# Operand addresses from registers in a feed-forward's matmuls, at 512, 256 and 128 columns

## Chip, cores and metric

The kernel runs on all 8 cores of one Trainium2 chip. Each core takes half of one of four sequences as its own 2048 tokens; there is no traffic between cores. The metric is the device time of the slowest core in microseconds (us).

## The reference

With `xn = layernorm(x)` for x of 4 x 4096 x 1024, the result is the sum of x, a linear-attention block on xn, and a mixture of 8 experts on xn. The part that matters here is the dense feed-forward inside the attention block:

```python
x = x + linear_attention(x, Wq, bq, Wk, bk, Wv, bv, Wo, bo)
x = layer_norm(x, g1, beta1)
y = jax.nn.relu(x @ W1 + b1) @ W2 + b2      # 1024 -> 4096 -> 1024
return layer_norm(x + y, g2, beta2)
```

## The kernel before

Everything is kept transposed: features on the 128 partitions, tokens along the columns. The phases run one after the other with a barrier between: A (layer norm, keys and values), MOE (the experts), B1 (queries and attention output), LN1, B2 (the dense feed-forward), LN2 and B4 (output). Each engine has its own instruction list, written out by hand; `em` appends an instruction, `wait` a wait on a semaphore (recorded under L244, the body of `wait`), `inc` makes the last instruction raise a semaphore. Every engine works its list in order.

The change is in B2, `emit_b2`. Its input `c_bf` holds 8 feature blocks (k) of 2048 tokens in bf16. The 4096 hidden features are worked in NGRP = 4 groups gg of GH = 8 blocks of 128. For each group:

- The hidden block, called h0 to h3 here after gg: for each of 8 blocks i, GpSimd's queue loads 128 x 1024 weights into one of two slots of `w1s`; for each of 4 token tiles tt of 512 columns, TensorE accumulates 8 matmuls (k) into PSUM bank tt (L1196); ScalarE applies the bias and ReLU into `h_b2` (L1204).
- The output block, y0 to y3: for each of 8 output blocks, weights go into a slot of `w2s`; for each of 4 token tiles, 8 matmuls (j) accumulate into bank 4 + tt (L1217); VectorE adds the bank to `x1_sb` (L1230, L1234).

So each of the eight blocks has 32 "groups of matmuls", one for each pair of weight slice and token tile, and 8 matmuls of 512 columns in each. Ahead of a group TensorE's list has its waits: for ScalarE's read of the bank or of all of `h_b2`, for VectorE's add, and at tt = 0 for the weights. Each matmul of the program is a weight load and a matmul on the chip, with both operand addresses constant. The weights' DMA into a slot waits for the last matmul that read it (L292 issues it).

Ahead of the first phase GpSimd's queue loads the constants; the last of them is `nwc_sb`, and TensorE, VectorE and ScalarE wait for all of them.

Of the kernel before, what the change touches and what calls it, by code (L numbers as in the profile page):

```python
# [7 lines left out]
BF16 = mybir.dt.bfloat16  # L8
I32 = mybir.dt.int32
AF = mybir.ActivationFunctionType  # L10
OP = mybir.AluOpType
# [3 lines left out]
KC = 8  # L15
NPAIR = 8
L = 4096
TOWN = 2048
# [5 lines left out]
GH = 8  # L24
# [6 lines left out]
SBUF_TOP = 229344  # L31
# [37 lines left out]
class KB:  # L69
# [37 lines left out]
    def _decl_dram(self):  # L107
        nc = self.nc
        dt = lambda n, s: nc.dram_tensor(n, s, F32, kind="ExternalInput").ap()
        self.xs = dt("xs", [L, D])  # L110
        self.wq_pk = dt("wq_pk", [KC, 128, D])
        self.wo_pk = dt("wo_pk", [KC, 128, D])
        self.wk_nat = dt("wk_nat", [D, D])
        self.wv_nat = dt("wv_nat", [D, D])
        self.w1_pk = dt("w1_pk", [FFC, 128, D])
        self.w2_pk = dt("w2_pk", [NGRP, KC, 128, GH * 128])
        self.ew1_pk = dt("ew1_pk", [NEXP, FFC, 128, D])
        self.ew2_pk = dt("ew2_pk", [NEXP, NGRP, KC, 128, GH * 128])
        self.bq_pp = dt("bq_pp", [128, KC])
        self.bo_pp = dt("bo_pp", [128, KC])  # L120
        self.g1_pp = dt("g1_pp", [128, KC])
        self.be1_pp = dt("be1_pp", [128, KC])
        self.g2_pp = dt("g2_pp", [128, KC])
        self.be2_pp = dt("be2_pp", [128, KC])
        self.b2a_pp = dt("b2a_pp", [128, KC])
        self.b1_pp = dt("b1_pp", [128, FFC])
        self.eb1_pp = dt("eb1_pp", [128, NEXP * FFC])
        self.bk_row = dt("bk_row", [1, D])
        self.bv_row = dt("bv_row", [1, D])
        self.eb2_rows = dt("eb2_rows", [NEXP, D])  # L130
        self.ident_c = dt("ident_c", [128, 128])
        self.onescol_c = dt("onescol_c", [128, 1])
        self.onesrow_c = dt("onesrow_c", [1, 128])
        self.e2_c = dt("e2_c", [16, NPAIR * 128])
        self.mkc_c = dt("mkc_c", [NEXP, 2])
        self.nwc_c = dt("nwc_c", [128, 2])
        self.ecol_c = dt("ecol_c", [NEXP, 1])
        self.out = nc.dram_tensor("out", [TOWN, D], F32, kind="ExternalOutput").ap()
        self.dbg = {}
        for name, shape in (("xnbf", [128, KC * TOWN]), ("msb", [128, NPAIR * 128]),  # L140
                            ("ksbd", [128, NPAIR * 16]), ("wrow", [NEXP, TOWN]),
                            ("accm", [128, KC * TOWN]), ("x1n", [128, KC * TOWN]),
                            ("accf", [128, KC * TOWN]), ("hall", [128, NGOWN]),
                            ("ktm", [128, 2 * D]), ("mstat", [128, NGOWN]),
                            ("rstat", [128, NGOWN]), ("x1_pre", [128, KC * TOWN]),
                            ("qsb", [128, KC * TOWN]), ("cbf", [128, KC * TOWN])):
            if name in self.debug:
                self.dbg[name] = nc.dram_tensor(
                    "dbg_" + name, shape, F32, kind="ExternalOutput").ap()
# [10 lines left out]
    def _decl_sbuf(self):  # L160
        sb = self._sb
# [11 lines left out]
        XB = 131072  # L173
        self.xnbf = sb("xnbf", [128, KC * TOWN], BF16, XB, 163840)
        self.xnfm = sb("xnfm", [128, KC * 1024], F32, XB, 163840)
        self.c_bf = sb("c_bf", [128, KC * TOWN], BF16, XB, 163840)
        TR = 163840
        self.xtm_a = sb("xtm_a", [128, 2 * D], F32, TR, 196608)
        self.ktm = sb("ktm", [128, 2 * D], BF16, TR + 8192, 196608)
# [15 lines left out]
        self.ln_s1 = sb("ln_s1", [1, 512], F32, TR + 24576, 196608)  # L195
        self.ln_s2 = sb("ln_s2", [1, 512], F32, TR + 26624, 196608)
        self.ln_s3 = sb("ln_s3", [1, 512], F32, TR + 28672, 196608)
        self.h_b2 = sb("h_b2", [128, GH * TOWN], BF16, TR, 196608)
        self.xtm_b4 = sb("xtm_b4", [128, 4 * D], F32, TR, 196608)
        self.otm_b4 = sb("otm_b4", [128, 4 * D], F32, TR + 16384, 196608)  # L200
        ST = 196608
        self.w1s = sb("w1s", [128, 2 * KC * 128], BF16, ST, 204800)
        self.w2s = sb("w2s", [128, 2 * GH * 128], BF16, ST + 4096, 204800)
        self.zbfb = sb("zbfb", [16, 512], BF16, ST + 4096, 204800)
        self.zb = sb("zb", [128, 2 * 512], BF16, ST + 5120, 204800)
        self.xt_b1 = sb("xt_b1", [128, 512], F32, ST + 6144, 204800)
# [20 lines left out]
        SZ = SM + 6656  # L227
# [5 lines left out]
        self.ecol_sb = sb("ecol_sb", [NEXP, 1], F32, SZ + 800)  # L233
        self.mkc_sb = sb("mkc_sb", [NEXP, 2], F32, SZ + 832)
        self.nwc_sb = sb("nwc_sb", [128, 2], F32, SM + 6592)
        assert SZ + 1024 <= SBUF_TOP - self.base, (SZ + 1024, SBUF_TOP - self.base)

    def em(self, e, fn):
        self.L[e].append(fn)
# [109 lines left out]
    def emit_aux(self):  # L349
        d = self.dma  # L350
        for k in range(KC):
            d("G", self.wk_sb[:, k * D:(k + 1) * D],
              self.wk_nat[k * 128:(k + 1) * 128, :], self.s_aux)
            d("G", self.wv_sb[:, k * D:(k + 1) * D],
              self.wv_nat[k * 128:(k + 1) * 128, :], self.s_aux)
        d("G", self.kvbias[0:1, 0:D], self.bk_row, self.s_aux)
        d("G", self.kvbias[0:1, D:2 * D], self.bv_row, self.s_aux)
        for dst, src in ((self.ident, self.ident_c), (self.onescol_bf, self.onescol_c),
                         (self.onesrow_bf, self.onesrow_c), (self.onesrow_f, self.onesrow_c),
                         (self.bq_sb, self.bq_pp), (self.bo_sb, self.bo_pp),  # L360
                         (self.g1_sb, self.g1_pp), (self.be1_sb, self.be1_pp),
                         (self.g2_sb, self.g2_pp), (self.be2_sb, self.be2_pp),
                         (self.b2a_sb, self.b2a_pp), (self.b1_sb, self.b1_pp),
                         (self.eb1_sb, self.eb1_pp), (self.ecol_sb, self.ecol_c),
                         (self.e2_sb, self.e2_c), (self.mkc_sb, self.mkc_c),
                         (self.nwc_sb, self.nwc_c)):
            d("G", dst[:], src, self.s_aux)
        self.aux_tgt = self.s_aux.n
        for e in "TVS":
            self.wait(e, self.s_aux, self.aux_tgt)  # L370
        self.em("V", lambda v: v.memset(self.m_sb[:], 0.0))
        self.em("V", lambda v: v.memset(self.ksbd[:], 0.0))
        self.inc("V", self.s_ve, 1)
# [804 lines left out]

    def emit_b2(self):
        ps = self.ps  # L1180
        hprev_tt = [0] * 4
        hlast_tt = [0] * 4
        mmY_tt = [0] * 4
        yadd_tt = [0] * 4
        for gg in range(NGRP):
            for i in range(GH):
                n = gg * GH + i
                slot, wv = self.w1_load(self.w1_pk[n])
                self.wait("T", self.s_w1[slot], wv)
                mmH_tt = [0] * 4  # L1190
                for tt in range(4):
                    self.wait("T", self.s_sc, hprev_tt[tt])
                    if i == 0:
                        self.wait("T", self.s_mm, mmY_tt[tt])
                    for k in range(KC):
                        self.em("T", lambda t, k=k, tt=tt, slot=slot: t.matmul(  # L1196
                            ps[tt][:], self.w1t(slot, k),
                            self.c_bf[:, k * TOWN + tt * 512:k * TOWN + (tt + 1) * 512],
                            start=(k == 0), stop=(k == KC - 1)))
                    mmH_tt[tt] = self.inc("T", self.s_mm, 1)  # L1200
                self.w1_ev.append((self.s_mm, mmH_tt[3]))
                for tt in range(4):
                    self.wait("S", self.s_mm, mmH_tt[tt])
                    self.em("S", lambda s, tt=tt, i=i, n=n: s.activation(  # L1204
                        self.h_b2[:, i * TOWN + tt * 512:i * TOWN + (tt + 1) * 512],
                        ps[tt][:], AF.Relu, bias=self.b1_sb[:, n:n + 1]))
                    hprev_tt[tt] = self.inc("S", self.s_sc, 1)
                hlast_tt = list(hprev_tt)
            for dout in range(KC):
                slot, wv = self.w2_load(self.w2_pk[gg, dout])  # L1210
                self.wait("T", self.s_w2[slot], wv)
                mmYc = [0] * 4
                for tt in range(4):
                    self.wait("T", self.s_sc, hlast_tt[tt])
                    self.wait("T", self.s_ve, yadd_tt[tt])
                    for j in range(GH):
                        self.em("T", lambda t, j=j, tt=tt, slot=slot: t.matmul(  # L1217
                            ps[4 + tt][:], self.w2t(slot, j),
                            self.h_b2[:, j * TOWN + tt * 512:j * TOWN + (tt + 1) * 512],
                            start=(j == 0), stop=(j == GH - 1)))  # L1220
                    mmYc[tt] = self.inc("T", self.s_mm, 1)
                self.w2_ev.append((self.s_mm, mmYc[3]))
                if dout == KC - 1:
# [138 lines left out]
def host_pack(inputs):  # L1362
# [25 lines left out]
        "e2_c": make_e2(),  # L1388
        "ecol_c": np.arange(NEXP, dtype=np.float32).reshape(NEXP, 1),
        "mkc_c": np.tile(np.array([[1.0, -7.0]], np.float32), (NEXP, 1)),  # L1390
        "nwc_c": np.tile(np.array([[-0.5, 1.5]], np.float32), (128, 1)),
    }
    return {k: np.ascontiguousarray(v) for k, v in shared.items()}
# [25 lines left out]
```

How the kernel before makes its waits and increments, by code:

```python
    def wait(self, e, sem, val):  # L242
        if val > 0:
            self.L[e].append(lambda x, s=sem.h, v=val: x.wait_ge(s, v))
            self.meta[e].append(("wait", sem.name, val))
# [4 lines left out]
        def fn(x, prev=prev, s=sem.h, n=n):  # L250
            prev(x).then_inc(s, n)
```

## Time and profile before

| what | us |
|---|---|
| median of 3 timed runs | 5573.26 (5572.04 to 5573.68) |
| span of the profiled execution, slowest core (core 5) | 5571.1 |
| spans of the 8 cores | 5563.2 to 5571.1 |
| TensorE matmuls busy | 4834.6 |
| dense feed-forward, first to last matmul | 4929.46 to 5373.0 |

The span runs from the first to the last recorded instruction of a core; the timed runs hold a little more around it, 2.2 us by the median. A matmul's recorded duration overlaps that of the next, so the distance between starts is read for its price. Instructions that an engine's sequencer works itself, such as waits and register moves, are marked with a q behind the engine's name and count as no busy time; TensorE's sequencer stands under PEldq.

### The profile page before, as it was taken

Reading aid. Unit: us, or ns where it says so; the run is one execution under the profiler, and the core shown is the slowest. Engines: PE = TensorE matmul, PEld = TensorE weight load, DVE = VectorE, ACT = ScalarE, POOL = GpSimd, SP = SyncE. Lnnn points to the kernel's source line nnn. Section 1 sums busy time; section 2 is a strip of 40 time slices with the busy share of each in tenths; the row PEclk is TensorE's granted clock in tenths of the full one; section 3 lists DMA queues with packets and bytes.
Section 4 is the critical chain, followed back from the end, with each engine's and each line's share of the span. In section 5 each row is a group of like instructions: output and inputs, shape, how many; then the busy total and the mean of one; then the engine's idle time right before and its main releaser. Section 6 shows DMA issues by size and latency. Waiting matters only on the chain.

```text
span 5571.1 us, 56564 instructions; the slowest of 8 cores (5563.2 to 5571.1 us)
## 1 busy us (share of the span) xinstructions
PE 4834.6 (87%) x21673; PEld 2132.1 (38%) x21673; DVE 1710.5 (31%) x3210; ACT 1154.4 (21%) x2204; POOL 352.8 (6%) x676
## 2 busy tenths in 40 slices
PE   4777599999999999999999999999999744469973
PEld 2333234444444444444444444444444211124422
DVE  3454322222222222222222222222222322422136
ACT  3444211111111111111111111111111111321221
POOL 1000000000000000000000000000000000000000
PEclk8777799999999999999999999999999856679975
DMA  3000022222222222222222222222221212012213
GB/s 58 31 31 31 14 36 38 36 37 40 39 35 38 38 35 38 38 36 37 38 38 37 38 38 35 38 38 37 36 39 30 34 38 46 12 25 40 37 21 121
DMA packets 105431, 209.45 MB, mean 38 GB/s; under 512 B 12832, under 2 KB 12976, under 8 KB 105168
## 3 DMA queue, kind: packets, MB, share of 16 engines
q0 software_dynamic: 93360, 172.23, 20.1%
q1 hardware_dynamic: 11808, 33.60, 1.8%
q8 instruction: 178, 2.92, 0.2%
q14 instruction: 85, 0.70, 0.0%
HBM read 361.06 MB, written 8.39 MB: 66 GB/s over the span
## 4 chain that ended last, share of the span: by engine, by line
PE 81%; DVE 7%; ACT 5%; issue 3%; DMA 3%; POOL 0%; DVEq 0%; ACTq 0%; SPq 0%; POOLq 0%
PE ps L785 32%; PE ps L823 32%; PE ps L1196 4%; PE ps L1217 4%; PE ps L481 3%; DMA xt_b<-xs 2%; PE ps L829 1%; PE ps L461 1%; PE ps L1016 1%; DVE ln_t L1148 1%; DVE acc L847 1%; DVE scol L417 1%; PE ps L995 1%; ACT xtm_a L439 1%; DMA xtm_b<-xs 1%
## 5 line engine op out<-in xcount | busy, mean ns | idle before, releaser
L785 PE MATMUL ps<-xnbf,w1s 128*128 128x512 bf16 x8192 | 1827.3, 382 | 53.7 <-DVE wb L770 32.4
L785 PEld LDWEIGHTS ps<-xnbf,w1s 128*128 128x128 bf16 x8192 | 799.8, 98 | 1047.9 <-issue 107.9
L823 PE MATMUL ps<-h_hi,w2s 128*128 128x512 bf16 x4096 | 923.5, 384 | 22.5 <-DVE acc L847 22.5
L823 PE MATMUL ps<-h_lo,w2s 128*128 128x512 bf16 x4096 | 904.9, 379 | 0.0
L847 DVE TENSOR_TENSOR acc<-acc,ps 128x512 f32<-128x512 f32 x992 | 615.4, 683 | 834.3 <-PE ps L823 532.5
L795 ACT ACTIVATE h_lo<-ps,eb_sb 128x512 bf16<-128x512 f32 x512 | 310.7, 690 | 1551.2 <-PE ps L785 1551.2
L795 ACT ACTIVATE h_hi<-ps,eb_sb 128x512 bf16<-128x512 f32 x512 | 310.7, 690 | 1460.9 <-PE ps L785 1460.9
L823 PEld LDWEIGHTS ps<-h_hi,w2s 128*128 128x128 bf16 x4096 | 404.8, 99 | 521.6 <-issue 51.4
L823 PEld LDWEIGHTS ps<-h_lo,w2s 128*128 128x128 bf16 x4096 | 400.9, 98 | 483.2
L803 DVE TENSOR_TENSOR h_lo<-h_lo,wb 128x512 bf16<-128x512 bf16 x512 | 183.4, 420 | 950.9 <-ACT h_lo L795 950.9
L803 DVE TENSOR_TENSOR h_hi<-h_hi,wb 128x512 bf16<-128x512 bf16 x512 | 183.3, 420 | 898.8 <-ACT h_hi L795 898.8
L292 POOL DMA_DIRECT2D w2s<-ew_pk x256 | 135.1, 528 | 1736.4 <-PE ps L823 1187.3
L292 POOL DMA_DIRECT2D w1s<-ew_pk x256 | 135.3, 529 | 1694.8 <-PE ps L785 1694.8
L1196 PE MATMUL ps<-c_bf,w1s 128*128 128x512 bf16 x1024 | 223.0, 381 | 22.1 <-DMA w1s<-w_pk 22.1
L1217 PE MATMUL ps<-h_b,w2s 128*128 128x512 bf16 x1024 | 221.7, 379 | 0.0
L1196 PEld LDWEIGHTS ps<-c_bf,w1s 128*128 128x128 bf16 x1024 | 100.5, 98 | 145.2 <-issue 25.5
L1204 ACT ACTIVATE h_b<-ps,b_sb 128x512 bf16<-128x512 f32 x128 | 88.2, 689 | 305.3 <-PE ps L1196 305.3
L1234 DVE TENSOR_TENSOR x_sb<-x_sb,ps 128x512 f32<-128x512 f32 x96 | 66.1, 688 | 265.4 <-PE ps L1217 265.4
L1217 PEld LDWEIGHTS ps<-h_b,w2s 128*128 128x128 bf16 x1024 | 100.2, 98 | 120.8
L461 PE MATMUL ps<-ident,xtm_a 128*128 128x128 f32 x256 | 58.7, 372 | 100.9 <-ACT xn L444 62.4
L995 PE MATMUL ps<-ident,xt_b 128*128 128x128 f32 x128 | 34.8, 427 | 119.6 <-DVE xt_b L987 119.6
L511 DVE TENSOR_SCALAR elu_a<-ps 128x512 f32<-128x512 f32 x64 | 41.2, 686 | 240.3 <-PE ps L485 240.3
(186 smaller groups left out, 2301.2 us busy)
## 6 DMA issues: line engine op xcount, KB each, us to landing
w1s<-ew_pk POOLq DMA_DIRECT2D x256, 256.0 KB, 3.6
w2s<-ew_pk POOLq DMA_DIRECT2D x256, 256.0 KB, 3.6
xtm_a<-xs SPq DMA_DIRECT2D x32, 512.0 KB, 3.4
xt_b<-xs SPq DMA_DIRECT2D x32, 256.0 KB, 2.7
w1s<-w_pk POOLq DMA_DIRECT2D x32, 256.0 KB, 3.7
w2s<-w_pk POOLq DMA_DIRECT2D x32, 256.0 KB, 3.7
xtm_b<-xs POOLq DMA_DIRECT2D x16, 512.0 KB, 10.4
out<-otm_b SPq DMA_DIRECT2D x16, 512.0 KB, 9.0
```

The costliest lines, as they stand in the source:

```text
L292: self.em(e, lambda x, o=out, i=in_: x.dma_start(out=o, in_=i))
L461: self.em("T", lambda t, xt=xt, c=c, j=j: t.transpose(ps[4][:, j * 128:(j + 1) * 128], xt[:, c * 128:(c + 1) * 128], self.ident[:]))
L481: self.em("T", lambda t, k=k, hh=hh, lh=lhs(k, g): t.matmul(ps[hh][:], lh, self.wk_sb[:, k * D + hh * 512:k * D + (hh + 1) * 512], start=( ...
L785: self.em("T", lambda t, k=k, tt=tt, slot=slot: t.matmul(ps[tt][:], self.w1t(slot, k), self.xnbf[:, k * TOWN + tt * 512:k * TOWN + (tt + 1 ...
L795: self.em("S", lambda s, tt=tt, i=i, hreg=hreg, e=e, n=n: s.activation(hreg[:, i * TOWN + tt * 512:i * TOWN + (tt + 1) * 512], ps[tt][:], ...
L803: self.em("V", lambda v, tt=tt, i=i, hreg=hreg, e=e: v.tensor_mul(hreg[:, i * TOWN + tt * 512:i * TOWN + (tt + 1) * 512], hreg[:, i * TOWN ...
L823: self.em("T", lambda t, j=j, tt=tt, slot=slot, hreg=hreg, lp=last_plain: t.matmul(ps[4 + tt][:], self.w2t(slot, j), hreg[:, j * TOWN + tt ...
L847: self.em("V", lambda v, dst=dst, tt=tt: v.tensor_add(dst, dst, ps[4 + tt][:]))
L995: self.em("T", lambda t, xt=xt, cc=cc, pb=pb: t.transpose(ps[pb][:, cc * 128:(cc + 1) * 128], xt[:, cc * 128:(cc + 1) * 128], self.ident[:]))
L1196: self.em("T", lambda t, k=k, tt=tt, slot=slot: t.matmul(ps[tt][:], self.w1t(slot, k), self.c_bf[:, k * TOWN + tt * 512:k * TOWN + (tt + 1 ...
L1204: self.em("S", lambda s, tt=tt, i=i, n=n: s.activation(self.h_b2[:, i * TOWN + tt * 512:i * TOWN + (tt + 1) * 512], ps[tt][:], AF.Relu, bi ...
L1217: self.em("T", lambda t, j=j, tt=tt, slot=slot: t.matmul(ps[4 + tt][:], self.w2t(slot, j), self.h_b2[:, j * TOWN + tt * 512:j * TOWN + (tt ...
```

## The change

B2's groups of matmuls are put into two functions, `h_group` and `y_group`. At the start of B2 TensorE loads four offsets (0, 512, 1024, 1536) from a small table `off_c`, which one more constant load brings to `off_sb`, into registers. In each group `fresh` copies two of them into new registers, and `address` computes an operand's address from one by register arithmetic, so that the weight load or matmul takes its address from a register. The offsets give the same addresses as before. Which operand does so, and how many columns a matmul has, differs by gg:

| gg | hidden: weights / moving / columns | output: weights / moving / columns |
|---|---|---|
| 0 | register / register / 512 | constant / register / 512 |
| 1 | register / register / 256 | register / constant / 512 |
| 2 | constant / register / 256 | register / register / 512 |
| 3 | register / constant / 128 | register / constant / 256 |

With fewer columns a group has 16 or 32 matmuls in place of 8, each with its own weight load; the results are the same sums. `c_bf`, `h_b2`, `w1s` and `w2s` are declared 128 columns longer, so that the registers' stated bounds fit; nothing is written there.

```diff
+        self.off_c = nc.dram_tensor("off_c", [1, 32], I32, kind="ExternalInput").ap()
...
+        self.off_sb = sb("off_sb", [1, 32], I32, SZ + 1024)
...
-                         (self.nwc_sb, self.nwc_c)):
+                         (self.nwc_sb, self.nwc_c), (self.off_sb, self.off_c)):
...
         ps = self.ps
+        nc = self.nc
         hprev_tt = [0] * 4
         hlast_tt = [0] * 4
         mmY_tt = [0] * 4
         yadd_tt = [0] * 4
+        wide = (512, 512, 256, 128)
+        off = {}
+        held = []
+        serial = [0]
+
+        def setup(t):
+            for n, c in (("z", 0), ("t1", 4), ("t2", 8), ("t3", 12)):
+                off[n] = t.alloc_register(name="off_" + n)
+                t.load(off[n], self.off_sb[0:1, c:c + 1])
+            return t.nop()
+
+        self.em("T", setup)
+
+        def fresh(t, n, top):
+            serial[0] += 1
+            reg = t.alloc_register(name="at%d" % serial[0])
+            t.reg_alu(reg, off[n], 0, OP.add)
+            held.append(reg)
+            return t.snap(reg, donate=True, min_val=0, max_val=top)
+
+        def address(t, kind, v, tensor, width):
+            cache = t.get_value_cache()
+            ap = tensor[:, bass.ds(v, width)]
+            t.lower_ap(ap, for_matmul_weights=(kind == "w"))
+            base = tensor.manual_sbuf_range[0] + (254 if kind == "w" else 0)
+            for part in (v, v * 2):
+                reg = cache.lower(part)
+                if all(reg != o for o in held):
+                    t.free_register(reg)
+            held.append(cache.lower(v * 2 + base))
+            return ap
+
+        def give_back(t):
+            for reg in held:
+                t.free_register(reg)
+            held.clear()
+
+        def h_group(t, gg, tt, slot):
+            N = (512, 256, 256, 128)[gg]
+            lhs = [self.w1t(slot, k) for k in range(KC)]
+            z = fresh(t, "z", 128)
+            c = fresh(t, ("z", "t1", "t2", "t3")[tt], max(tt, 1) * 512)
+            if gg != 2:
+                lhs = [address(t, "w", z + (slot * 1024 + k * 128), self.w1s, 128) for k in range(KC)]
+            for q in range(0, 512, N):
+                for k in range(KC):
+                    rh = self.c_bf[:, k * TOWN + tt * 512 + q:k * TOWN + tt * 512 + q + N]
+                    if gg != 3:
+                        rh = address(t, "m", c + (k * TOWN + q), self.c_bf, N)
+                    r = t.matmul(ps[tt][:, q:q + N], lhs[k], rh, start=(k == 0), stop=(k == KC - 1))
+            give_back(t)
+            return r
+
+        def y_group(t, gg, tt, slot):
+            z = fresh(t, "z", 128)
+            c = fresh(t, ("z", "t1", "t2", "t3")[tt], max(tt, 1) * 512)
+            sts = [self.w2t(slot, j) for j in range(GH)]
+            mvs = [self.h_b2[:, j * TOWN + tt * 512:j * TOWN + (tt + 1) * 512] for j in range(GH)]
+            N = 256 if gg == 3 else 512
+            if gg in (1, 2, 3):
+                sts = [address(t, "w", z + (slot * 1024 + j * 128), self.w2s, 128) for j in range(GH)]
+            for q in range(0, 512, N):
+                for j in range(GH):
+                    if gg in (0, 2) and q == 0:
+                        mvs[j] = address(t, "m", c + j * TOWN, self.h_b2, 512)
+                    r = t.matmul(ps[4 + tt][:, q:q + N], sts[j], mvs[j][:, q:q + N],
+                                 start=(j == 0), stop=(j == GH - 1))
+            give_back(t)
+            return r
+
         for gg in range(NGRP):
             for i in range(GH):
                 n = gg * GH + i
@@ -1192,11 +1265,7 @@
                     self.wait("T", self.s_sc, hprev_tt[tt])
                     if i == 0:
                         self.wait("T", self.s_mm, mmY_tt[tt])
-                    for k in range(KC):
-                        self.em("T", lambda t, k=k, tt=tt, slot=slot: t.matmul(
-                            ps[tt][:], self.w1t(slot, k),
-                            self.c_bf[:, k * TOWN + tt * 512:k * TOWN + (tt + 1) * 512],
-                            start=(k == 0), stop=(k == KC - 1)))
+                    self.em("T", lambda t, gg=gg, tt=tt, slot=slot: h_group(t, gg, tt, slot))
                     mmH_tt[tt] = self.inc("T", self.s_mm, 1)
                 self.w1_ev.append((self.s_mm, mmH_tt[3]))
                 for tt in range(4):
@@ -1213,11 +1282,7 @@
                 for tt in range(4):
                     self.wait("T", self.s_sc, hlast_tt[tt])
                     self.wait("T", self.s_ve, yadd_tt[tt])
-                    for j in range(GH):
-                        self.em("T", lambda t, j=j, tt=tt, slot=slot: t.matmul(
-                            ps[4 + tt][:], self.w2t(slot, j),
-                            self.h_b2[:, j * TOWN + tt * 512:j * TOWN + (tt + 1) * 512],
-                            start=(j == 0), stop=(j == GH - 1)))
+                    self.em("T", lambda t, gg=gg, tt=tt, slot=slot: y_group(t, gg, tt, slot))
                     mmYc[tt] = self.inc("T", self.s_mm, 1)
                 self.w2_ev.append((self.s_mm, mmYc[3]))
                 if dout == KC - 1:
...
+        "off_c": (np.arange(32, dtype=np.int32) * 128).reshape(1, 32),
```

## Rows read from the trace of the kernel before

**Rows 1.** The page: busy time by engine, and chain shares.

```profile
PE 4834.6 (87%) x21673; PEld 2132.1 (38%) x21673; DVE 1710.5 (31%) x3210; ACT 1154.4 (21%) x2204; POOL 352.8 (6%) x676
...
PE 81%; DVE 7%; ACT 5%; issue 3%; DMA 3%; POOL 0%; DVEq 0%; ACTq 0%; SPq 0%; POOLq 0%
```

**Rows 2.** Chain in order of time over the stage: start us, us, what.

```profile
4925.62 3.70 DMA w1s<-w_pk
4929.46 56.80 PE ps L1196 x256
4986.25 55.25 PE ps L1217 x256
...
5317.77 55.27 PE ps L1217 x256
```

**Rows 3.** Stretches of the stage: busy us (count) by engine, clock, DMA share, GB/s.

```profile
4929.40:5041.50 112.10, 112.04 (x513) 50.56 (x514) 23.27 (x31) 22.05 (x32) 8.45 (x16) 0.99 0.25 39
...
5262.50:5373.00 110.50, 110.50 (x513) 49.90 (x510) 22.02 (x32) 22.14 (x33) 7.51 (x15) 1.00 0.22 34
```

**Rows 4.** Waits in the stage: us in total, times, longest us.

```profile
ACT h_b L1204 <- PE ps L1196: 305.3, 128, 56.3
DVE x_sb L1234 <- PE ps L1217: 264.4, 95, 56.3
POOL w2s L292 <- PE ps L1217: 202.7, 24, 19.1
POOL w1s L292 <- PE ps L1196: 196.4, 24, 19.1
DVE x_sb L1230 <- PE ps L1217: 94.4, 32, 64.1
```

**Rows 5.** Timeline before a group boundary, ScalarE and VectorE: start us, us.

```profile
5096.86 0.69 ACT L1204 ACTIVATE h_b<-ps,b_sb 128x512 bf16<-128x512 f32 x1 [1.04 <-PE ps L1196]
...
5098.66 0.69 DVE L1234 TENSOR_TENSOR x_sb<-x_sb,ps 128x512 f32<-128x512 f32 x1 [56.23 <-PE ps L1217]
```

**Rows 6.** TensorE at that boundary: matmuls, weight loads, the queue's waits (source L244).

```profile
5101.13 0.81 PE L1217 MATMUL ps<-h_b,w2s 128*128 128x512 bf16 x3
...
5101.13 0.31 PEld L1217 LDWEIGHTS ps<-h_b,w2s 128*128 128x128 bf16 x2
...
5101.56 0.10 PEld L1217 LDWEIGHTS ps<-h_b,w2s 128*128 128x128 bf16 x1
...
L244 PEldq EVENT_SEMAPHORE  x2: 51/51/51, 5101.4 to 5101.5; - x2
```

**Rows 7.** Source L80, the program's start: duration ns min/median/max, first and last start us.

```profile
L80 SPq MOVE  x5: 29/29/42, 0.0 to 0.2; - x5
L80 DVEq MOVE  x5: 36/36/44, 0.1 to 0.4; - x5
L80 ACTq MOVE  x5: 29/29/35, 0.1 to 0.4; - x5
L80 POOLq MOVE  x5: 29/29/35, 0.2 to 0.4; - x5
L80 PEldq MOVE  x5: 29/29/33, 0.3 to 0.7; - x5
```

**Rows 8.** Timeline of TensorE in a burst of small matmuls.

```profile
349.27 0.22 PE L554 MATMUL ps<-vtm,ktm 128*128 128x128 bf16 x1 [1.73 <-DVE vtm L540]
349.33 0.17 PE L557 MATMUL ps<-onescol_bf,ktm 128*128 128x1 bf16 x1
349.35 0.22 PE L554 MATMUL ps<-vtm,ktm 128*128 128x128 bf16 x1
...
349.84 0.22 PE L554 MATMUL ps<-vtm,ktm 128*128 128x128 bf16 x1
349.89 0.17 PE L557 MATMUL ps<-onescol_bf,ktm 128*128 128x1 bf16 x1
```

**Rows 9.** Two stretches of the attention stage, columns as in rows 3.

```profile
4470.00:4500.00 30.00, 19.16 (x76) 7.39 (x75) 16.43 (x21) 6.69 (x10) 2.11 (x4) 0.84 0.24 36
4500.00:4530.00 30.00, 12.21 (x28) 3.77 (x28) 7.78 (x12) 7.03 (x20) 0.00 (x0) 0.50 0.12 35
```

**Rows 10.** GpSimd's last constant loads, and who waited for them.

```profile
18.83 0.73 POOL L292 DMA_DIRECT2D mkc_sb<-mkc_c  x1
19.33 0.80 POOL L292 DMA_DIRECT2D nwc_sb<-nwc_c  x1
...
DVE m_sb L371 <- DMA nwc_sb<-nwc_c: 37.9, 1, 37.9
```

**Rows 11.** Timeline of the stage's start, all engines.

```profile
4924.81 0.21 ACT L300 ACTIVATE dum<-dum 128x2 uint32<-128x2 uint32 x1
4925.62 1.06 POOL L292 DMA_DIRECT2D w1s<-w_pk  x2 [153.49 <-ACT dum L300]
4929.43 0.14 PEld L1196 LDWEIGHTS ps<-c_bf,w1s 128*128 128x128 bf16 x2 [23.61 <-issue]
4929.46 0.59 PE L1196 MATMUL ps<-c_bf,w1s 128*128 128x512 bf16 x1 [22.07 <-DMA w1s<-w_pk]
```

More of the change, by code:

```diff
@@ L175, in _decl_sbuf @@
         self.xnfm = sb("xnfm", [128, KC * 1024], F32, XB, 163840)
-        self.c_bf = sb("c_bf", [128, KC * TOWN], BF16, XB, 163840)
+        self.c_bf = sb("c_bf", [128, KC * TOWN + 128], BF16, XB)
         TR = 163840
@@ L197, in _decl_sbuf @@
         self.ln_s3 = sb("ln_s3", [1, 512], F32, TR + 28672, 196608)
-        self.h_b2 = sb("h_b2", [128, GH * TOWN], BF16, TR, 196608)
+        self.h_b2 = sb("h_b2", [128, GH * TOWN + 128], BF16, TR)
         self.xtm_b4 = sb("xtm_b4", [128, 4 * D], F32, TR, 196608)
@@ L201, in _decl_sbuf @@
         ST = 196608
-        self.w1s = sb("w1s", [128, 2 * KC * 128], BF16, ST, 204800)
-        self.w2s = sb("w2s", [128, 2 * GH * 128], BF16, ST + 4096, 204800)
+        self.w1s = sb("w1s", [128, 2 * KC * 128 + 128], BF16, ST, 204800)
+        self.w2s = sb("w2s", [128, 2 * GH * 128 + 128], BF16, ST + 4096)
         self.zbfb = sb("zbfb", [16, 512], BF16, ST + 4096, 204800)
@@ L235, in _decl_sbuf @@
         self.nwc_sb = sb("nwc_sb", [128, 2], F32, SM + 6592)
-        assert SZ + 1024 <= SBUF_TOP - self.base, (SZ + 1024, SBUF_TOP - self.base)
+        self.off_sb = sb("off_sb", [1, 32], I32, SZ + 1024)
+        assert SZ + 1024 + 128 <= SBUF_TOP - self.base, (SZ + 1024, SBUF_TOP - self.base)
     def em(self, e, fn):
```

## The prediction

> **What bounds the kernel now.** I read the page's head first: TensorE is busy 87% of the span and carries 81% of the chain that ended last [rows 1]. The change touches one stage, the dense feed-forward, so the next view is the chain in order of time over that stage. It is eight blocks of 256 matmuls, one hidden (L1196) and one output (L1217) block for each of four groups gg, and nothing else: 4929.46 to 5373.04 us, 443.6 us [rows 2]. A block after the first takes 55.25 us, or 215.8 ns for each 512-column matmul, at a granted clock of 1.00, which is 2.4 GHz [rows 2, 3]; 512 columns at 2.4 GHz are 213.3 ns, so the array streams almost without a break. The matmul rows show 379 to 381 ns for one because matmuls overlap; the spacing counts, not the duration. ScalarE and VectorE wait for TensorE 305 and 359 us of this stage [rows 4]: they have slack. TensorE's sequencer was never late. The question is whether that stays so.
>
> Two rows about the sequencer decide it. First, order. Between two groups of eight matmuls the code has two semaphore waits; both results were ready by 5097.55 us, when the last hidden activation ended and VectorE had stood idle for 56 us [rows 5]. Yet the waits ran at 5101.4 and 5101.5 us, behind the weight load of 5101.35 and ahead of the matmul of 5101.56 us to which it belongs [rows 6]. So the sequencer was not a group ahead, but about one matmul: a sequencer instruction is reached when the weight load ahead of it has gone. Second, speed. Five register moves on TensorE's queue at the program's start take 29 ns each but start over 0.4 us, 100 ns apart [rows 7]. The two waits also start 0.1 us apart at 51 ns each [rows 6]; a move 22 ns shorter would come each 80 ns. By contrast weight loads and matmuls go out fast: eight pairs of a 128-column and a one-column matmul start every 81 ns, four instructions each, so 20 ns an instruction or 40 ns for a load with its matmul [rows 8].
>
> **The change, part by part.** The group functions issue `fresh` twice (2 register instructions) and `address` once for each register-held operand. An address is written as v, 2v and 2v plus the base: I count three instructions. Eight addresses cost 24. Weight addresses are all computed ahead of a group's first matmul; moving addresses stand just before their matmul. So a group of 512 output columns, 32 per block, has:
> h0 50 register instructions and 8 matmuls; y0 26 and 8; h1 74 and 16; y1 26 and 8; h2 50 and 16; y2 50 and 8; h3 26 and 32; y3 26 and 16. Together 328 x 32 = 10,496, and 1,536 more matmuls with their weight loads.
>
> No row prices a register addition. I take 85 ns, between the 80 and 100 of rows 6 and 7, since the move is the nearest instruction. Bounds: 29 ns (the move's own duration, no gap) and 105 ns (two waits). A matmul is priced by spacing: 216 ns for 512 columns, 56 ns for 128 (from 349.27 to 349.33 us [rows 8]), 109 ns for 256 (estimate: 106.7 ns at 2.4 GHz and the same 2.5 ns as 215.8 shows over 213.3).
>
> Where each matmul has its own address, the sequencer needs 3 x 85 + 40 = 295 ns for it, over 216, so it sets the pace and the array time is hidden. Such a group costs two waits (210) plus its register instructions plus 40 per matmul. Where only weight addresses are computed, 26 x 85 = 2210 ns pass before the first load, and only the matmul in flight and the one pending cover them (two spacings less 40 ns); then the array runs as now. For 32 groups each:
> h0 210+4250+320 = 4780 ns, 153.0 us; y0 210+2210+320 = 2740, 87.7; h1 210+6290+640 = 7140, 228.5; y1 210+2210+1727-390 = 3757, 120.2; h2 210+4250+640 = 5100, 163.2; y2 as h0, 153.0; h3 210+2210+1792-70 = 4142, 132.5; y3 210+2210+1744-180 = 3984, 127.5. Sum 1165.6 us against 443.6 now: **+722 us**.
>
> A rule of the Trainium skill speaks against this order: TensorE: Matmul & The Clock Gate, in the section on the 16 sub-arrays, gives TensorE's queue as 64 deep. With a queue that deep the 2210 ns would overlap the group before. The waits of rows 6 don't show such a lead. By the rule the sum would be that of the first rival below.
>
> The clock. In the attention stage, where TensorE works in bursts with gaps between, one stretch of 30 us was granted 0.84 and the next 0.50, which is 1.2 GHz throughout [rows 9]. The changed stage has gaps of 2 us in each group; I take 0.67, midway, as a mean of the two levels. That is 321 ns for 512 columns, 82 for 128, 162 for 256. Only array-bound blocks feel it, less the two spacings that cover the next prologue: y1 6 x 105 ns, h3 30 x 26, y3 14 x 53, times 32: **+69 us**. The bounds are 0 (the clock stays up, as now [rows 3]) and, at 1.2 GHz throughout, where the 295 ns of an addressed 512-column matmul no longer hide 427, about +197.
>
> A register-addressed load or matmul may leave the sequencer more slowly than a constant one. There are 4,608 (of a group's instructions 16, 8, 32, 8, 16, 16, 32, 16 in the order above, times 32). The nearest rows are the same instructions at 20 ns [rows 8], so 0; the upper bound is a wait's 0.1 us [rows 6], +80 ns each, about +320 us because y1 and part of y3 hide theirs. The same page says in its section on what happens when a matmul is issued that TensorE's sequencer needs about 62 ns for a matmul where it handles it in microcode. By that price, 42 ns more each, an estimate would be at most +194 us; rows 8 show that constant addresses don't pay it here.
>
> Small parts. The table of offsets adds one DMA on GpSimd's queue behind nwc_sb, whose landing VectorE and the rest await until 37.9 us; issues there stand 0.50 us apart [rows 10]: +0.5 us (0 to 1). The four register loads come after the stage's barrier. TensorE then waits anyway from about 4925.0 us for the first weights, issued 4925.62 and used 4929.46 [rows 11]: 0, and what exceeds 4.4 us if they are slow. No row shows a register load; each at a whole weight transfer's 3.7 us [rows 2] would expose 10 us. The larger buffers add no instruction. Weight prefetches on GpSimd's queue wait for TensorE 399 us [rows 4], so they follow it; ScalarE and VectorE only wait longer.
>
> **Sum.** 722 + 69 + 0.5 = +791.5. The profiled execution spans 5571.1 us; the median of the timed runs is 5573.26, 2.2 us around it. 5573.3 + 791.5 = **6365 us**. I call 0.2% (11 us) the least that tells a change from none here.
>
> **Rivals.**
> Deep queue: register instructions run ahead of the array. Then each block takes the larger of sequencer and array time: y1 falls to 210+2210+320 = 2740 ns, h3 to 3700, y3 to 3060; that takes 76 us off the 722, and without array-bound blocks the clock term goes: 5573.3 + 646.5 = 6220 us. For it: a register instruction is not a wait; the Trainium skill's queue depth, named above, would allow it. Against it: the order in rows 6. Chance 0.08.
> Cheap instructions: 29 to 65 ns each, because the spacing of rows 7 belongs to the start of the program. At 55 ns a 512-column address costs 205 ns, under 216; the same sum gives +400, and with the clock term +469: 6042 us. At 29 ns it is +178: 5751. For it: the other engines' moves start 50 to 75 ns apart [rows 7]. Chance 0.24.
> Slow register-addressed loads and matmuls: up to 80 ns more each, 6365 + 320 = 6685 us. For it: their address must be read first; nothing in the trace speaks against it. Chance 0.20.
> Not slower: an address folds into one instruction, at no more than 29 ns, and the queue is deep. Then h1 needs 210 + 26 x 29 + 640 = 1604 ns, less than 16 x 109 = 1744, and what is left is mainly the small matmuls' overhead, the extra 2.5 ns and h3's dispatch: about +4 us, 5577 us, within 0.2%. It decides only while sequencer time stays under 1.73 us a group. Against it: rows 6 and 7 both. Chance 0.03, 0.01 of it faster.
> My forecast, serial at 70 to 105 ns, has the remaining 0.45.
>
> **Range and chances.** The cheap rival at 55 ns with the covered prologues gives about 5965 at the lower side, the slow one 6685 at the upper, where the full clock term adds another 130 at most; the extreme corners, 5751 and beyond 6750, I leave out with the folded case. 5900 to 6750. Slower 0.97, same 0.02, faster 0.01.
>
> **What would show each step.** Some 10,500 register instructions on TensorE's queue and 3,584 matmuls in the stage; start spacing of register instructions near 85 ns. TensorE's idle time in the stage ended by "issue", not by a semaphore. Blocks in the order h1 longest (about 229 us), then h2, h0 and y2, and y0 shortest (88); y0 against y1, which have the same register count in other places, tells serial prologues (y1 longer by a third) from a deep queue (equal). Granted clock between 0.5 and 1.0. Stages before and after unchanged. I am wrong if an address is not three instructions, if the register addition is far from 85 ns, or if a register-addressed matmul has a price of its own; the sum scales with the first two almost in proportion.

## The result and the profile after

The changed kernel takes 6256.31 us against 5573.26, a ratio of 1.1227 with a 95% interval of [1.1194, 1.1259]. (The median of its three timed runs is 6495.98; in the two longer ones the cores of one die show a lower granted clock, and the comparison leaves them out.) The profiled execution took 6256.31 us and spans 6254.8 on its slowest core, core 0. The forecast was 6365.

The page's head, with the rows that answer to [rows 1], and the two matmul lines of the changed stage (busy us, mean ns of one, idle time before them and what ended most of it):

```profile
PE 5189.2 (83%) x23209; PEld 2248.9 (36%) x23209; DVE 1710.5 (27%) x3210; ACT 1150.7 (18%) x2204; POOL 353.3 (6%) x677
...
PE 78%; issue 8%; DVE 7%; ACT 5%; DMA 3%; POOL 0%; DVEq 0%; ACTq 0%; SPq 0%; POOLq 0%
...
L1237 PE MATMUL ps<-c_bf,w1s 128*128 (+1 forms) x2304 | 490.3, 320 | 221.4 <-issue 215.6
...
L1253 PE MATMUL ps<-h_b,w2s 128*128 (+2 forms) x1280 | 307.5, 368 | 133.3 <-issue 132.6
```

There are 1,536 more matmuls, as counted. VectorE, ScalarE and GpSimd do what they did; the "issue" share of the chain went from 3% to 8%. Of the 354.7 us for which TensorE stands idle ahead of these matmuls, 348.2 end by "issue": no semaphore or transfer released it; its own sequencer was late. Idle time is half of the loss. The other half stands as busy time: the matmuls of the stage are busy for 797.8 us, where before it was 444.7, since matmuls that come one by one overlap less, and in four blocks the granted clock is lower.

The waits of the stage, which answer to [rows 4] (us in total, times, longest):

```profile
ACT h_b L1273 <- PE ps L1237: 955.2, 128, 171.7
DVE x_sb L1299 <- PE ps L1253: 807.4, 95, 250.2
POOL w1s L294 <- PE ps L1237: 592.9, 24, 55.7
```

ScalarE, VectorE and GpSimd's queue wait about three times as long for TensorE as before; nothing else became late.

The stage's eight blocks, as windows from h0 to y3 (start:end, length, busy us and count of PE, PEld, DVE, ACT and POOL, granted clock, DMA share, GB/s); before, each took 55.3 to 56.8 us at a clock of 0.99 to 1.00 [rows 2, 3]:

```profile
4929.50:5090.00 160.50, 100.62 (x256) 28.14 (x257) 0.00 (x0) 21.30 (x31) 4.22 (x8) 0.73 0.08 14
5090.00:5184.00 94.00, 82.47 (x257) 24.47 (x256) 24.02 (x32) 0.69 (x1) 4.22 (x8) 0.99 0.14 23
5184.00:5428.80 244.80, 163.47 (x513) 53.56 (x514) 0.00 (x0) 21.98 (x32) 4.22 (x8) 0.50 0.06 10
5428.80:5516.70 87.90, 61.59 (x256) 23.20 (x257) 21.33 (x31) 0.00 (x0) 4.23 (x8) 0.98 0.16 25
5516.70:5689.10 172.40, 162.14 (x514) 53.29 (x512) 0.69 (x1) 21.98 (x32) 4.23 (x8) 0.51 0.08 13
5689.10:5855.20 166.10, 102.27 (x257) 28.57 (x258) 22.02 (x32) 0.00 (x0) 4.22 (x8) 0.71 0.09 14
5855.20:5966.40 111.20, 63.89 (x1024) 59.15 (x1025) 0.00 (x0) 22.07 (x33) 4.23 (x8) 0.98 0.12 20
5966.40:6056.90 90.50, 60.98 (x512) 47.79 (x512) 21.33 (x31) 0.00 (x0) 3.28 (x7) 1.00 0.12 19
```

Together 1127.4 us, where before had 443.6: 683.8 more, and the whole kernel took 683.05 more. All of the loss is here. The forecast had 153.0, 87.7, 228.5, 120.2, 163.2, 153.0, 132.5 and 127.5. Five blocks are longer than that by 52.4 us together; y1, h3 and y3 are shorter by 90.6.

Two rows answer to [rows 7], the register instructions by source line (L1204 is in `fresh`, L1211 in `address`; duration ns min/median/max, first and last start us):

```profile
L1204 PEldq ALU_OP  x512: 32/32/42, 4926.9 to 6052.6; - x171
...
L1211 PEldq ALU_OP  x9728: 32/36/37, 4927.1 to 6054.9; - x199
```

They are 10,240, not the 10,496 counted: where the offset is zero (a row of eight addresses has one, the weights' in one slot of two) an address takes two instructions, not three.

### The profile page after: what moved, and what is told of

The parts are those of the page before. It is cut to its first block, busy times and chain, and to the rows that moved or that the text cites. A ratio compares the mean times of both kernels' runs of the same rounds, so it can differ in the third digit from the quotient of the medians.

```text
span 6254.8 us, 69882 instructions; the slowest of 8 cores (6245.8 to 6254.8 us)
## 1 busy us (share of the span) xinstructions
PE 5189.2 (83%) x23209; PEld 2248.9 (36%) x23209; DVE 1710.5 (27%) x3210; ACT 1150.7 (18%) x2204; POOL 353.3 (6%) x677
## 4 chain that ended last, share of the span: by engine, by line
PE 78%; issue 8%; DVE 7%; ACT 5%; DMA 3%; POOL 0%; DVEq 0%; ACTq 0%; SPq 0%; POOLq 0%
PE ps L787 29%; PE ps L825 29%; PE ps L1237 8%; PE ps L1253 5%; PE ps L483 3%; DMA xt_b<-xs 1%; PE ps L831 1%; PE ps L463 1%; DVE ln_t L1150 1%; PE ps L1018 1%; DVE acc L849 1%; DVE scol L419 1%; PE ps L997 1%; ACT xtm_a L441 1%; DMA xtm_b<-xs 1%
## 5 line engine op out<-in xcount | busy, mean ns | idle before, releaser
L1237 PE MATMUL ps<-c_bf,w1s 128*128 (+1 forms) x2304 | 490.3, 320 | 221.4 <-issue 215.6
L1253 PE MATMUL ps<-h_b,w2s 128*128 (+2 forms) x1280 | 307.5, 368 | 133.3 <-issue 132.6
L1237 PEld LDWEIGHTS ps<-c_bf,w1s 128*128 (+1 forms) x2304 | 194.1, 103 | 518.8 <-issue 518.4
L1273 ACT ACTIVATE h_b<-ps,b_sb 128x512 bf16<-128x512 f32 x128 | 87.9, 687 | 955.2 <-PE ps L1237 955.2
L1253 PEld LDWEIGHTS ps<-h_b,w2s 128*128 (+1 forms) x1280 | 124.1, 100 | 316.5 <-issue 289.0
```

Of the source, the lines that this page charges most:

```text
L1237: r = t.matmul(ps[tt][:, q:q + N], lhs[k], rh, start=(k == 0), stop=(k == KC - 1))
L1253: r = t.matmul(ps[4 + tt][:, q:q + N], sts[j], mvs[j][:, q:q + N], start=(j == 0), stop=(j == GH - 1))
L1273: self.em("S", lambda s, tt=tt, i=i, n=n: s.activation(self.h_b2[:, i * TOWN + tt * 512:i * TOWN + (tt + 1) * 512], ps[tt][:], AF.Relu, bi ...
```

## The experiments

Two theories stood after the result. By the deep lead, a register instruction has a plain price, and the sequencer works far enough ahead that it overlaps the array. By the serial theory the sequencer is about one matmul ahead, as the prediction had it. Beside both stood the question whether a register-addressed load or matmul costs anything of its own. Where no ratio is given, a version's shortest time stands beside the shortest of the kernel before in the same set.

**The widths alone.** All addresses constant, the same numbers of columns:

```diff
-                lhs = [address(t, "w", z + (slot * 1024 + k * 128), self.w1s, 128) for k in range(KC)]
...
-                    if gg != 3:
-                        rh = address(t, "m", c + (k * TOWN + q), self.c_bf, N)
-                    r = t.matmul(ps[tt][:, q:q + N], lhs[k], rh, start=(k == 0), stop=(k == KC - 1))
+                    r = t.matmul(ps[tt][:, q:q + N], self.w1t(slot, k), rh, start=(k == 0), stop=(k == KC - 1))
```

> Constant addresses, the changed kernel's column counts (512, 256, 128), no register instruction in any group. If the register instructions are the whole cost: only the spacing of the small matmuls remains, 16 x 109 ns against 1727 in h1, h2 and y3 and 32 x 56 in h3, which is +0.7, +0.7, +0.7 and +2.1 us: about +4 us, 5577 us, within 0.2% of before. If a weight load does not hide under a 128-column matmul (81 ns a matmul in place of 56): h3 alone +28 us, 5600 us or more, and h3 visibly longer than its neighbours.

5582.14 against 5573.42 us. Its blocks y2, h3 and y3 as windows:

```profile
5214.72:5269.76 55.04, 54.78 (x251) 24.95 (x256) 21.32 (x31) 0.69 (x1) 4.25 (x8) 1.00 0.25 39
5269.76:5326.93 57.17, 57.17 (x1025) 57.17 (x1024) 0.69 (x1) 21.33 (x31) 4.25 (x8) 1.00 0.25 39
5326.93:5382.72 55.79, 55.79 (x515) 50.00 (x512) 21.32 (x31) 0.78 (x2) 3.29 (x7) 1.00 0.19 30
```

1,024 pairs of a weight load and a 128-column matmul take 57.17 us, 55.8 ns a pair: four times the instructions cost 2 us. The new widths are not where the time went.

**The arithmetic alone.** Every register instruction of the change stays, but the addresses used are constant:

```diff
-                lhs = [address(t, "w", z + (slot * 1024 + k * 128), self.w1s, 128) for k in range(KC)]
+                [address(t, "w", z + (slot * 1024 + k * 128), self.w1s, 128) for k in range(KC)]
...
-                        rh = address(t, "m", c + (k * TOWN + q), self.c_bf, N)
+                        address(t, "m", c + (k * TOWN + q), self.c_bf, N)
```

> All 10,240 register instructions of the changed kernel in their places, but every load and matmul has a constant address. If the register instructions alone set the pace: the changed kernel's time again, 6257 us within 1%. If register-addressed loads and matmuls have a share, it is missing here: at 20 to 40 ns for each of 4,608, 6070 to 6165 us.

6258.84 us, the changed kernel's time. Its h0, y0, h1, y1 and h3:

```profile
4931.96:5092.23 160.27, 102.96 (x256) 28.91 (x257) 0.00 (x0) 21.35 (x31) 4.22 (x8) 0.67 0.09 14
5092.23:5186.54 94.31, 82.83 (x257) 24.58 (x257) 24.02 (x32) 0.69 (x1) 4.22 (x8) 0.99 0.15 23
5186.54:5431.26 244.72, 163.39 (x513) 53.30 (x513) 0.00 (x0) 22.04 (x32) 4.23 (x8) 0.50 0.06 9
5431.26:5519.25 87.99, 61.98 (x256) 23.40 (x257) 21.32 (x31) 0.00 (x0) 4.22 (x8) 0.98 0.17 25
...
5857.71:5968.18 110.47, 62.30 (x1025) 57.67 (x1026) 0.00 (x0) 22.14 (x33) 4.23 (x8) 1.00 0.14 21
```

They agree with the change's to 0.7 us. The instructions that compute the addresses cost all of it; using a register's address costs nothing that can be measured here.

**Register addresses, computed once.** The opposite cut: the addresses are computed at the stage's start and held, and the loads and matmuls take them from registers as in the change. The first version:

```diff
+                kept["w1", m // 8, m % 8] = address(t, "w", z + m * 128, self.w1s, 128)
+                kept["w2", m // 8, m % 8] = address(t, "w", z + m * 128, self.w2s, 128)
...
+                    lh = self.w1t(slot, k) if gg == 2 else kept["w1", slot, k]
```

> As the changed kernel in widths and in which operand takes its address from a register, but all addresses are computed once (93 register instructions at the stage's start) and held, so a moving operand with a register address always reads the first columns of its block and not those of its token tile. If a register-addressed load or matmul costs the sequencer no more than a constant one: width_only plus 93 x 94 ns, 5573 + 4 + 9 = 5586 us. If each costs up to 0.1 us: h3 32 x 120 ns = 3840 against 1792 (+66 us), h1 16 x 200 (+46), others some us: 5700 us or more.

5587.78 us, ratio 1.0008 [0.9972, 1.0044]. Here the two weight tensors share intermediate registers, so some held addresses may not be the ones meant. The second version gives each tensor a copy of its own (`copy_of`). Neither gives the feed-forward's results: one held address serves all token tiles, so a register-addressed moving operand reads the first columns of its block throughout, in the second version always of `c_bf`. The instructions and their sizes are those of the change:

```diff
+            rz, z1 = copy_of(t, "z", 128)
+            held.append(rz)
+            for m in range(16):
+                kept["w1", m // 8, m & 7] = address(t, "w", z1 + m * 128, self.w1s, 128)
+            drop(t, rz)
```

> held_addresses once more, with 40 held addresses: as the changed kernel in widths and in which operand is register-addressed, 120 register instructions in all, but a register-addressed moving operand always reads the first columns of a block of c_bf (in y0 and y2 too, where it should read h_b2). If register addressing is free for loads and matmuls: the time of width_only plus 120 x 94 ns = 11 us at the stage's start, 5588 us, with every block at its array time (55 to 58 us). If each costs up to 0.1 us: 5700 us or more, h3 the longest block.

5592.3 us against 5574.7. Its y2, h3 and y3, to be held against those of the widths alone:

```profile
5225.11:5280.15 55.04, 54.78 (x251) 24.95 (x256) 21.34 (x31) 0.69 (x1) 4.22 (x8) 1.00 0.25 39
5280.15:5337.32 57.17, 57.17 (x1025) 57.17 (x1024) 0.69 (x1) 21.30 (x31) 4.23 (x8) 1.00 0.24 39
5337.32:5393.10 55.78, 55.78 (x514) 50.00 (x512) 21.34 (x31) 0.78 (x2) 3.28 (x7) 1.00 0.19 30
```

To the hundredth of a microsecond the same blocks, with register addresses and without. The stage only starts some 11 us later, for 120 register instructions ahead of its first matmul, where nothing covers them (120 by 94 ns are 11.3 us).

**Only the weights held.** Moving addresses are computed as in the change, and 5,472 of the 10,240 register instructions are left:

```diff
-                lhs = [address(t, "w", z + (slot * 1024 + k * 128), self.w1s, 128) for k in range(KC)]
+            if gg != 3:
+                c = fresh(t, ("z", "t1", "t2", "t3")[tt], max(tt, 1) * 512)
...
+                    lh = self.w1t(slot, k) if gg == 2 else kept["w1", slot, k]
```

> The changed kernel with its 32 weight addresses computed once and held in registers; the moving addresses are computed as before, 5,472 register instructions in all. By the total of the sequencer's time: h0 88, y0 91, h1 170, y1 55 (array), h2 170, y2 92, h3 57 (array), y3 56 (array) = 779 us against 443.6, and 9 us at the start: 5917 us. If the price hung on the register-addressed weight loads themselves, which all stay, it would remain near 6257 us.

Fastest run 5902.1 us, ratio 1.0588 [1.0563, 1.0614]. Its h0, h1, y1 and y3:

```profile
4941.02:5026.09 85.07, 81.17 (x250) 24.57 (x255) 0.00 (x0) 21.38 (x32) 4.24 (x8) 0.98 0.16 26
...
5115.16:5283.17 168.01, 163.24 (x512) 53.33 (x514) 0.68 (x1) 21.55 (x32) 4.25 (x8) 0.51 0.08 13
5283.17:5339.23 56.06, 55.80 (x251) 25.20 (x256) 21.33 (x31) 0.44 (x1) 4.25 (x8) 0.98 0.25 38
...
5650.10:5705.89 55.79, 55.79 (x515) 50.01 (x512) 21.32 (x31) 0.78 (x2) 3.29 (x7) 1.00 0.21 30
```

A block whose addresses are all held or constant (y1, y3) is back at 56 us; one that still computes them pays by their number. No version that was run beats the kernel before: the less of the arithmetic is left, the nearer it comes.

**A dose of register instructions.** 512-column matmuls with constant addresses as before the change, and n additions ahead of each group; the result of the additions is not used:

```diff
+        def adds(t):
+            reg = t.alloc_register(name="dose%d" % serial[0])
+            serial[0] += 1
+            for _ in range(10):
+                t.reg_alu(reg, off["z"], 0, OP.add)
+            t.free_register(reg)
```

> The kernel before (512 columns, constant addresses) with 10 register additions ahead of each of the 256 groups. If the sequencer runs a group or more ahead of the array, a group's 10 x 93 + 2 x 106 + 8 x 20 = 1300 ns lie under its 1727 ns of array time: no change, 5573 to 5576 us. If it is only about one matmul ahead: 930 + 212 - 390 = 752 ns a group are exposed, +190 us, 5765 us.

5576.38 us against 5573.42: 2,560 additions, some 96 ns apart or 246 us of sequencer time, are hidden. A window of 200 us in the stage shows TensorE busy throughout:

```profile
5000.00:5200.00 200.00, 199.05 (x908) 90.23 (x925) 42.29 (x59) 38.80 (x57) 16.38 (x31) 1.00 0.25 38
```

The serial theory (190 us more) falls with this run. With 24 a group:

> The kernel before with 24 register additions ahead of each of the 256 groups. If the sequencer runs ahead and only its total counts: a hidden group takes 24 x 94 + 133 (1.25 waits) + 8 x 17 = 2525 ns and an output group 24 x 94 + 239 (2.25 waits) + 8 x 17 = 2631 ns in place of 1727, 660 us against 443.6 for the stage: +216 us, 5790 us. If it is only one matmul ahead, the additions stand in the open beside the 1727 ns: +520 us, 6095 us.

Fastest run 5778.9 us, ratio 1.0374 [1.0354, 1.0394], near the deep lead's 5790 and far from the serial theory's 520 us more. The matmul lines and the additions in 5 us:

```profile
L1235 PE MATMUL ps<-c_bf,w1s 128*128 128x512 bf16 x1024 | 242.9, 380 | 97.5 <-issue 97.5
L1243 PE MATMUL ps<-h_b,w2s 128*128 128x512 bf16 x1024 | 241.5, 378 | 87.9 <-issue 87.9
...
L1229 PEldq ALU_OP  x50: 32/32/32, 5005.0 to 5010.0; - x50
```

Now "issue" ends nearly all of the idle time, as in the change.

**The same 24, three ahead of each matmul:**

```diff
             for k in range(KC):
+                adds(t)
                 r = t.matmul(ps[tt][:], self.w1t(slot, k),
```

> The same 24 additions a group, three ahead of each matmul. If only the total of the sequencer's time counts, but each change between register instructions and a load with its matmul costs some 30 ns more (as blocks y0 and y1 of the changed kernel suggest, 94.0 and 88.0 us): 61 us more than dose24, about 5850 us. If place does not matter at all: the same as dose24. If a serial lead of one matmul ruled, this form would be the cheaper one by far, since 3 x 94 + 40 = 322 ns a matmul gives 2.8 us a group against 3.8.

5815.83 us, 37 more than in one piece: over 2,048 matmuls 18 ns each, not the 30 expected. A pair that stands between register instructions costs the sequencer more than one that follows another pair.

**How far ahead: bursts.** The same mean dose of 12 a group, given in bursts: 24 ahead of every second group, 48 of every fourth, 96 of every eighth.

```diff
+            turn[0] += 1
+            if turn[0] % 8 != 1:
+                return
...
+            for _ in range(96):
+                t.reg_alu(reg, off["z"], 0, OP.add)
```

> The kernel before with 24 register additions ahead of every second group, 12 a group on average, so that the sequencer's total stays under the array's. A burst takes 24 x 94 = 2256 ns and its group's waits. If a full queue holds the sequencer about 3.9 us ahead of the array: hidden, 5573 to 5577 us. If the lead is one group of 8 matmuls (1.73 us): some 700 ns open 128 times, +95 us. If it is one matmul: about 2 us open each, +260 us.

5576.25 us against 5572.82: hidden, but for some 3 us.

> The same average in bursts of 48 ahead of every fourth group (those of token tile 0). A burst takes 4512 ns and about 260 ns of waits and first dispatch. With a lead of 3.9 us: some 0.9 to 1.1 us open 64 times, +65 us, 5638 us. With an unlimited queue: no change. With a lead of one group: +190 us.

Fastest run 5653.95 us, ratio 1.0132 [1.0071, 1.0193]. Matmuls in the stage, in the profiled execution of 5682.54 us (start, us, count, idle time before):

```profile
5104.15 7.07 PE L1240 MATMUL ps<-c_bf,w1s 128*128 128x512 bf16 x32 [0.79 <-issue]
5112.28 7.07 PE L1240 MATMUL ps<-c_bf,w1s 128*128 128x512 bf16 x32 [1.07 <-issue]
```

Four groups run without a break, then a gap. 48 additions 97 ns apart with two waits are 4.87 us; the gaps are mostly 0.7 to 1.4, so 3.5 to 4.2 us were covered.

> The same average in bursts of 96 ahead of every eighth group. A burst takes 9024 ns and about 260 ns of waits and first dispatch. With a lead of 3.9 us: 5.4 us open 32 times, +175 us, 5748 us. With an unlimited queue: no change. With a lead of one group: +240 us.

Fastest run 5879.53 us, ratio 1.0594 [1.0480, 1.0708], where 5748 was expected: a miss by 131 us. One burst's additions, matmuls about it, and a window of the stage:

```profile
L1234 PEldq ALU_OP  x96: 32/32/32, 5110.9 to 5120.1; - x96
...
5142.60 15.93 PE L1240 MATMUL ps<-c_bf,w1s 128*128 128x512 bf16 x63 [5.55 <-issue]
5165.11 16.61 PE L1240 MATMUL ps<-c_bf,w1s 128*128 128x512 bf16 x63 [6.58 <-issue]
...
5100.00:5200.00 100.00, 74.04 (x292) 31.12 (x297) 12.02 (x16) 14.43 (x21) 4.76 (x9) 0.84 0.15 24
```

95 intervals in 9.2 us are 97 ns an addition. Two things were left out of the expectation. The 64 matmuls after a gap take 15.3 to 16.9 us, 16.3 in the mean, instead of 13.8, at a granted clock of 0.84 in this window: with such gaps the clock does fall, some 2.5 us a burst. And the gaps are 5.4 to 7.4 us, some 6.5 in the mean, where a cover of 3.9 us, as behind the shorter bursts, leaves 5.6 of 9.5 (96 by 97 ns and two waits). 32 bursts by 2.5 and 0.9 us are 109 of the 131 us; some 20 more lie ahead of the stage, which begins that much later on this core (first addition at 4949.4 us, on six of the other seven cores between 4916 and 4926).

The gaps are of two kinds, and the trace shows what parts them. Ahead of a burst the list has the wait for the slice's weights. The waits just before the bursts that end in the gaps of 5.55 and 6.58 us, and the weights' transfer for the second:

```profile
L246 PEldq EVENT_SEMAPHORE  x3: 51/51/51, 5133.0 to 5133.2; - x3
...
L294 POOL DMA_DIRECT2D w1s<-w_pk x1: 535/535/535, 5152.2 to 5152.2; - x1
...
DMA to landing us min/median/max: 3.5/3.5/3.5
...
L246 PEldq EVENT_SEMAPHORE  x2: 51/51/51, 5155.7 to 5155.8; - x2
```

The first burst's weights had landed at 5121.7 us, long before; its first wait ran 4.0 us before the array ran dry at 5137.05. The second's landed at 5155.65, and the wait ran at 5155.7: the sequencer had stood at it, and only 2.9 us of matmuls were left, up to 5158.53. It is the same in all 31 gaps: 7 follow weights that had landed 10 us or more before the wait, and are 5.4 to 5.6 us; 24 follow a wait that ended within 0.1 us of the landing, and are 6.4 to 7.4. So the cover of 3.9 us holds where nothing keeps the sequencer waiting.

## Why the prediction was right on the whole, and the step that failed

**The step that failed** is "So the sequencer was not a group ahead, but about one matmul: a sequencer instruction is reached when the weight load ahead of it has gone." [Rows 6] show two waits just ahead of a group's first weight load, that of 5101.56 us (its matmul starts at 5101.78), and the prediction took them for that group's waits. They were those of a group further on. The end of the stage could have told it, since no later group's waits exist there. The waits and the last matmuls of the kernel before:

```profile
L244 PEldq EVENT_SEMAPHORE  x9: 51/51/51, 5363.2 to 5367.4; - x9
...
5370.70 2.32 PE L1217 MATMUL ps<-h_b,w2s 128*128 128x512 bf16 x10
```

The last wait ran at 5367.4 us, and the group that it guards, the last eight of these ten matmuls, began two spacings after 5370.70, at 5371.13: 3.7 us later, or 17 matmuls of 215.8 ns. So the two waits of [rows 6] belong to a group that began about 3.7 us on, the second after the one beside them. Since the results were ready by either reading (for the group further on, VectorE's add had ended at 5101.08 us), these rows alone fit both; they could not bear the conclusion. In the changed kernel the lead is plain. A group of y1: its register instructions, then the matmuls of that stretch:

```profile
L1211 PEldq ALU_OP  x23: 32/36/36, 5451.4 to 5453.5; - x23
...
5450.97 1.89 PE L1253 MATMUL ps<-h_b,w2s 128*128 128x512 bf16 x8 [0.90 <-issue]
5453.64 0.59 PE L1253 MATMUL ps<-h_b,w2s 128*128 128x512 bf16 x2 [0.79 <-issue]
```

While the eight matmuls of one group run (5450.97 to 5452.86), the sequencer computes the next group's addresses. So they overlap, and the test that the prediction named came out for the deep queue: y1 (87.9 us) is no longer than y0 (94.0).

The Trainium skill (TensorE: Matmul & The Clock Gate, the section on the 16 sub-arrays) gives TensorE's queue as 64 deep. That rule had the direction right, and the rival built on a deep lead, at 6220 us, came closer than the forecast: it had 87.7, 118.4 and 97.9 us for y1, h3 and y3, and they took 87.9, 111.2 and 90.5. The lead measured here is 17 to 18 pairs of a load and a matmul, some 36 instructions; no run shows 64. The range, 5900 to 6750 us, held that rival too, so the time alone could not tell the two apart.

**The other steps.**
- The sequencer becomes the bound of this stage, and the others wait for it: right, by the idle time that ends in "issue" and by the arithmetic alone.
- 85 ns a register instruction: close. They start 94 to 97 ns apart at 32 to 36 ns each. That the spacing and not the duration is the price, which [rows 7] suggested, held; the cheap rival (29 to 65 ns) falls.
- 10,496 of them: 10,240, as told above.
- 40 ns for a pair: about right where pairs stand between register instructions. In y0 a group takes 94.0 / 32 = 2.94 us; less 25 instructions at 94 ns and 2.25 waits at 106 (two, and one in four groups for the weights) that leaves 349 ns for 8 pairs, 44 each. In y1, where they follow one another, the same sum (87.9 us, 25.5 instructions) leaves 14.
- The 52.4 us by which h0, y0, h1, h2 and y2 are longer is thus the mis-sized price: 250 instructions a group at 85 ns were 21.25 us, 243.5 at 94 are 22.89, and 32 times the difference is 52.4. Two smaller slips cancel: two waits, 210 ns, were taken for every group, where hidden groups have 1.25 and output groups 2.25 (35 ns a group too much in the mean), and the pairs cost 43 ns, not 40 (36 too little).
- The clock, +69 us: it did fall, to 0.50 in h1, 0.51 in h2 and 0.73 and 0.71 in h0 and y2, but cost next to nothing. There the array has time to spare: h0 took 160.5 us at 0.73 and 160.3 at 0.67 in the arithmetic alone. Two stretches of h1's matmuls:

```profile
5306.52 5.08 PE L1237 MATMUL ps<-c_bf,w1s 128*128 x16 [2.49 <-issue]
5314.12 1.97 PE L1237 MATMUL ps<-c_bf,w1s 128*128 x6 [2.53 <-issue]
```

Sixteen in 5.08 us are 0.32 us apart, more than 213 ns, which 256 columns take at 1.2 GHz. With the weights held, h1 has twice h0's matmuls and register instructions but the same waits, at 0.51 against 0.98: twice 85.07 us less 32 times 0.13 for the waits is 165.9, and it took 168.01. So half the clock cost some 2 us there. And in y1, h3 and y3, where the term was placed, the clock stayed at 0.98 to 1.00.
- Register-addressed loads and matmuls, priced at 0 with a bound of +320: 0, by the arithmetic alone from one side and the clean held addresses from the other. The slow rival falls. The Trainium skill's 62 ns for a matmul handled in microcode (TensorE: Matmul & The Clock Gate, the section on what happens when a matmul is issued) is not paid here: 1,024 matmuls came every 55.8 ns.
- The extra matmuls alone, and the table's load: under 9 us together by the widths alone.

In sum: 791.5 forecast, less 90.6 for y1, h3 and y3, plus 52.4 for the others, less 69 for the clock, is 684.3; measured 683.05. The mechanism, a sequencer that must compute addresses one slow instruction at a time, was right. Its overlap with the array was not. That the forecast came as near as 109 us is in part luck: a price a little too low made good some of what a lead too short had added.

## What to carry to other kernels

A register instruction on TensorE's list costs about 94 ns of its sequencer; taking an address from a register costs nothing that these runs can measure. Ten per group of eight 512-column matmuls disappeared behind the array, with 24 the sequencer set the pace; by the prices here (2.25 waits at 106 ns, 14 a pair) some 14 fit, which is an estimate. So compute such an address once and hold it. To read from a trace how far a sequencer runs ahead, match each wait to the work that it guards, counted from the end of a stage where no later wait exists; the work that stands next to it in time may be another's.

## What the runs showed that was not expected

- TensorE's sequencer leads its array by about 3.7 us, 17 matmuls of 512 columns. That hides 24 register instructions in a row, not 48.
- The lead is shorter where the sequencer stands at a wait: with weights that had just landed 2.9 us were left, and the gap behind 96 additions was 6.6 us instead of 5.5.
- A pair of a weight load and a matmul costs the sequencer about 44 ns between register instructions and 14 ns behind another pair.
- A granted clock of 0.50 over the whole of h1 cost next to nothing, because the sequencer set the pace; after the 6 us gaps of the longest bursts, where the array was the bound again, a clock that had fallen cost some 2.5 us in each 16.
